# Two quantised FFNs around attention: the up*silu products go ahead of the rounding in each step

### Which function is being tuned?

```python
def _L0_ffn_ref(x, w_gate, w_up, w_down):          # H = 256, I = 704
    def fp4_quant_dequant(x):                       # blocks of 16 along the last dim
        xb = x.reshape(shape[:-1] + (shape[-1] // BLOCK, BLOCK))
        scale = jnp.max(jnp.abs(xb), axis=-1, keepdims=True) / 6.0
        scale = jnp.maximum(scale, jnp.float32(1e-12))
        xn = xb / scale
        idx = jnp.searchsorted(_MID, jnp.abs(xn))
        q = _GRID[idx] * jnp.sign(xn) * scale
        return q.reshape(shape)
    def fp4_linear(x, w):
        return jnp.einsum('bsk,nk->bsn', fp4_quant_dequant(x), fp4_quant_dequant(w))
    gate = fp4_linear(x, w_gate)
    y = fp4_linear(x, w_up)
    h = jax.nn.silu(gate) * y
    return fp4_linear(h, w_down)

x = x + 0.5 * _L0_ffn_ref(_layernorm(x), w_gate, w_up, w_down)
x = x + attention(_layernorm(x))                    # 16 heads of 16
x = x + 0.5 * _L0_ffn_ref(_layernorm(x), w_gate, w_up, w_down)
```

### What was edited?

In most steps TensorE does gate and up of tile i first, then turns z of tile i+1, projects tile i-3 down and turns h of tile i-2. VectorE does the products of tile i first (one half of them in the first steps) and then rounds z and h. ScalarE does both silus first. In the first FFN the add and the subtract on the down weights stand around the second half product of step 1, GpSimd scales them up ahead of the first h, all turns of them are in TensorE's step 2, and 12 spare matmuls stand there in place of 24. In the second FFN GpSimd's Newton steps for the norm are split: one ahead of the first h, two behind it. The last step of each FFN keeps the old order. The diff, cut to its core:

```diff
-    DOWN_ROUNDED, DOWN_TURNED = 0, 2
+    DOWN_ADDED, DOWN_ROUNDED, DOWN_TURNED = 1, 0, 2
+    EARLY_TO = NT - 1
     FILL, FILL_FROM, STATISTICS = 4, 3, 4
     Z_FROM = NQ
 
-    IDLE = {(2, "turn"): 12, (2, "gate_up"): 12}
+    IDLE = {(2, "turned"): 12}
...
     def gpsimd_step(self, pool, i):
+        if i == self.DOWN_ROUNDED:
+            self.down.scale_up(pool, self.nc.gpsimd)
         if i == self.STATISTICS:
             self.half_norm.newton(pool, 0, *self.NORMS[1], range(3))
-
-    def gpsimd_end(self, pool, i):
-        if i == self.DOWN_ROUNDED:
-
-            pool.wait_ge(self.h_step, self.h_steps + 1)
-            self.down.scale_up(pool, self.nc.gpsimd)
...
+    def products_first(self, i):
+
+        return 1 if i == 1 else 2 if 2 <= i < self.EARLY_TO else 0
+
     def scalar_mid(self, act, i):
-        if i == 1:
+        if i == self.DOWN_ADDED:
...
     def tensor_mid(self, pe, i):
         if i == self.DOWN_TURNED:
-            self.turn_down(pe, range(0, 2))
-
-    def tensor_early(self, pe, i):
-        if i == self.DOWN_TURNED + 1:
-            self.turn_down(pe, range(2, (PAIR + 1) // 2))
+            self.turn_down(pe, range((PAIR + 1) // 2))
...
-    def vector_mid(self, dve, i):
-        if i == 1:
-            self.down.add(dve)
-            self.down.subtract(dve)
+    def vector_mid(self, dve, i, half):
+        if i == self.DOWN_ADDED:
+            (self.down.add, self.down.subtract)[half](dve)
...
+                def gate_up_first(i, q, live):
+                    silu_half(i, 0, live)
+                    silu_half(i, 1, live)
+                    if i + 1 == lead.HELD:
+                        keep_h(i - TURN, live)
+                        front.magnitude_act(act, i + 2)
+                        front.keep_act(act, i + 1, ps_zT)
+                    else:
+                        if live(1):
+                            front.keep_act(act, i + 1, ps_zT)
+                        if live(2):
+                            front.magnitude_act(act, i + 2)
+                        if early_z(i, live):
+                            lead.wait_norm(act, i + 4)
+                            front.normalise_act(act, i + 4)
+                    lead.scalar_turned(act, i)
+                    magnitude_h(i, q)
+                    if late_z(i, live) and i + 3 in joined:
+                        lead.wait_norm(act, i + 3)
+                        front.normalise_act(act, i + 3)
+                    if i + 1 != lead.HELD and live(-TURN):
+                        keep_h(i - TURN, live)
+                    if late_z(i, live) and i + 3 not in joined:
+                        lead.wait_norm(act, i + 3)
+                        front.normalise_act(act, i + 3)
...
+                    first = lead.products_first(i)
+                    if first:
+                        dve.wait_ge(h_step, (i - 1) * H_STEPS + 4)
+                    for a in range(first):
+                        product(a)
+                    round_z = live(2) and i + 2 not in (lead.HELD, lead.SOONER)
+                    if i == lead.DOWN_ADDED:
                         front.add(dve, i + 2)
-                    if live(-1) and by_halves(i - 1):
-                        last_rounded(0)
-                        last_rounded(1)
-                    elif live(-1):
-                        dve.wait_ge(h_abs, i)
-                        nc.vector.scalar_tensor_tensor(out=hs[:, 1 - q, :], in0=hA[:, 1 - q, :], scalar=ROUNDER, in1=hs[:, 1 - q, :],
-                                                       op0=ALU.max, op1=ALU.add).then_inc(h_step, 1)
-                    if live(2) and i + 2 not in (lead.HELD, lead.SOONER):
                         front.subtract(dve, i + 2)
-                    if live(-1) and not by_halves(i - 1):
-                        dve.wait_ge(h_step, (i - 1) * H_STEPS + 7)
-                        if live(-2):
-
-                            dve.wait_ge(hq_ready, i - 1)
-                        nc.vector.scalar_tensor_tensor(out=hr[:], in0=hA[:, 1 - q, :], scalar=ROUNDER, in1=hs[:, 1 - q, :],
-                                                       op0=ALU.max, op1=ALU.subtract).then_inc(h_step, 1)
-                    lead.vector_mid(dve, i)
-                    for a in range(2 if live(0) else 0):
-                        dve.wait_ge(silu_done, 2 * i + a + 1)
-                        nc.vector.tensor_tensor(half(h, a), up[:, a], half(silu, a), ALU.mult).then_inc(h_step, 1)
-                        if by_halves(i) and a == 0:
-                            last_scaled(0)
+                        lead.vector_mid(dve, i, 0)
+                        product(1)
+                        lead.vector_mid(dve, i, 1)
+                        add_h()
+                        subtract_h()
+                    else:
+                        if round_z:
+                            front.add(dve, i + 2)
+                        if live(-1) and by_halves(i - 1):
+                            last_rounded(0)
+                            last_rounded(1)
+                        elif live(-1):
+                            add_h()
+                        if round_z:
+                            front.subtract(dve, i + 2)
+                        if live(-1) and not by_halves(i - 1):
+                            subtract_h()
+                        for a in range(first, 2 if live(0) else 0):
+                            product(a)
+                            if by_halves(i) and a == 0:
+                                last_scaled(0)
...
+                def gate_up_first(i, q, live):
+                    gate_up(i, q, live)
+                    if i + 1 == lead.HELD:
+                        turn_h(i - TURN, i + 1)
+                        project_down(i)
+                        pe.wait_ge(hT_kept, i - TURN + 1)
+                        front.turn(pe, i + 1, ps_zT)
+                        return
+                    if live(1):
+                        turn_z(i, live)
+                    lead.keep_busy(pe, i, "turned")
+                    lead.tensor_mid(pe, i)
+                    if live(-DOWN):
+                        project_down(i)
+                    turn_h(i - TURN)
+
                 def step(i, q, live):
-                    first = i == 0
-                    lead.keep_busy(pe, i, "turn")
-                    if live(1) and not first and i + 1 != lead.HELD:
+                    if lead.products_first(i) == 2:
+                        gate_up_first(i, q, live)
+                        return
+                    if live(1) and i != 0:
                         turn_z(i, live)
                     if live(0):
-                        lead.keep_busy(pe, i, "gate_up")
-                        lead.tensor_early(pe, i)
-                        pe.wait_ge(zT_kept, i + 1)
-                        if first:
-                            lead.wait_weights(pe)
-                        for a in range(2):
-                            if live(-1):
-
-                                pe.wait_ge(h_step, (i - 1) * H_STEPS + a + 1)
-                            for k in range(KD):
-                                for c in (a, 2 + a):
-                                    last = nc.tensor.matmul(ps_gu[:, c, 0:HW], zT[:, q, k * P:(k + 1) * P],
-                                                            m.w_guT[:, k, c * HW:(c + 1) * HW], start=(k == 0), stop=(k == KD - 1))
-                            last.then_inc(gu_done, 1)
-                            if first and a == 0:
-                                turn_z(i, live)
-                    if i + 1 == lead.HELD:
-                        turn_z(i, live)
-                    if live(0):
+                        gate_up(i, q, live)
                         lead.tensor_mid(pe, i)
                     if live(-TURN):
                         turn_h(i - TURN)
                     if live(-DOWN):
-                        lead.wait_down(pe, i - DOWN)
-                        down(i - DOWN)
+                        project_down(i)
...
+    EARLY_TO = NQ - 1
+
+    def products_first(self, i):
+
+        return 1 if i in (1, 2) else 2 if 3 <= i < self.EARLY_TO else 0
...
         if i == 0:
-            self.norm.newton(pool, 1, CHUNK, NQ, range(3))
+            self.norm.newton(pool, 1, CHUNK, NQ, (0,))
+
+    def gpsimd_end(self, pool, i):
+        if i == 0:
+            self.norm.newton(pool, 1, CHUNK, NQ, (1, 2))
```

More of the change, by code:

```diff
@@ L155, with take_steps @@
     SOONER = None
+    DOWN_ADDED = None
     def sync(self, sp):
         pass
-    def take_steps(self, h_step, steps):
-        self.h_step, self.h_steps = h_step, steps
+    def take_steps(self, h_made):
+        self.h_made = h_made
+    def products_first(self, i):
+        return 0
     def wait_down(self, pe, tile):
-        pass
-    def tensor_early(self, pe, i):
         pass
@@ L177, in scalar_mid, with scalar_turned @@
         pass
-    def scalar_end(self, act, i):
+    def scalar_turned(self, act, i):
         pass
@@ L838, in scale_down @@
```

(127 more changed lines are left out.)

11 lines of the change are left out of this document (5 added, 6 removed).

### Where does the old version spend its time?

One profiled execution on the slowest core, in us unless ns is written; L12 is line 12 of the kernel. 1 busy time (PEld: TensorE's weight loads), 2 busy tenths in 40 slices (PEclk: granted clock), 3 DMA queues, 4 the chain that ended last, 5 costly groups with the idle time before them and its releaser, 6 DMA issues. The chain is left out here.

```text
span 672.2 us, 9827 instructions; the slowest of 8 cores (667.5 to 672.2 us)
## 1 busy us (share of the span) xinstructions
PE 630.7 (94%) x3224; PEld 298.5 (44%) x3224; DVE 566.8 (84%) x1066; ACT 432.2 (64%) x818; POOL 153.5 (23%) x215
## 2 busy tenths in 40 slices
PE   0698999999899999999999999999999999998997
PEld 0575777777655433333223232333332223355675
DVE  5988978897559999999999998999999984688784
ACT  3544456685563577777777788777777777843432
POOL 3465455551043500000100100001001010126421
PEclk9999999999999999999999999999999999999999
DMA  8200000000046440300301203003000000000001
GB/s 241 75 2 5 0 1 0 1 0 1 1 123 163 119 95 1 72 9 1 72 9 31 50 1 73 8 2 71 9 2 4 7 1 9 1 1 0 1 16 48
DMA packets 16579, 22.30 MB, mean 33 GB/s; under 512 B 4112, under 2 KB 12816, under 8 KB 16400
## 3 DMA queue, kind: packets, MB, share of 16 engines
q1 hardware_dynamic: 16528, 21.67, 13.0%
HBM read 14.75 MB, written 5.77 MB: 31 GB/s over the span
## 5 line engine op out<-in xcount | busy, mean ns | idle before, releaser
L1681 DVE TENSOR_REDUCE row_max<-ps 128x1 f32<-128x512 f32 x512 | 323.3, 682 | 24.9 <-PE ps L1812 24.3
L1812 PE MATMUL ps<-K,Q 96*128 96x512 bf16 x512 | 191.8, 382 | 1.4 <-issue 0.9
L1899 PE MATMUL ps<-Q,K 99*128 99x512 bf16 x512 | 169.8, 379 | 0.2 <-ACT V L1631 0.2
L1660 ACT ACTIVATE y<-ps 128x512 f32<-128x512 f32 x256 | 131.9, 603 | 37.4 <-PE ps L1899 37.0
L1660 ACT ACTIVATE yT<-ps 128x512 f32<-128x512 f32 x256 | 132.0, 602 | 37.2 <-PE ps L1899 35.9
L1232 PE MATMUL ps<-w_ffn,zT 128*128 128x352 f32 x384 | 118.3, 460 | 5.3 <-DVE h_f L1095 3.8
L1812 PEld LDWEIGHTS ps<-K,Q 96*128 96x128 bf16 x512 | 49.4, 97 | 152.8 <-DVE row_max L1681 88.4
L1232 PEld LDWEIGHTS ps<-w_ffn,zT 128*128 128x128 f32 x384 | 71.1, 190 | 41.5 <-issue 3.3
L1899 PEld LDWEIGHTS ps<-Q,K 99*128 99x128 bf16 x512 | 49.6, 98 | 54.0 <-ACT y L1660 5.4
L1821 PE MATMUL ps<-yT,V 128*32 128x512 f32 x512 | 68.2, 605 | 0.5 <-ACT yT L1660 0.5
L1821 PE MATMUL ps<-y,V 128*32 128x512 f32 x512 | 68.2, 605 | 0.0
(11 more groups left out here) (150 smaller groups left out, 665.4 us busy)
## 6 DMA issues: line engine op xcount, KB each, us to landing
k_parts<-qk_part SPq DMA_DIRECT2D x24, 128.0 KB
K<-k_parts SPq DMA_DIRECT2D x7, 384.0 KB, 4.9
K<-k_parts SPq DMA_DIRECT2D x7, 256.0 KB, 5.9
q_parts<-qk_part SPq DMA_DIRECT2D x12, 128.0 KB
Q<-q_parts SPq DMA_DIRECT2D x16, 96.0 KB, 2.3
x_res<-in_x SPq DMA_DIRECT2D x2, 512.0 KB, 10.4
x_res<-in_x SPq DMA_DIRECT2D x1, 1024.0 KB, 13.2
Q<-q_parts SPq DMA_DIRECT2D x16, 64.0 KB, 2.1
```

The lines of the kernel that those rows point to most:

```text
L1660: nc.scalar.activation(probs[(DUO * n + c // 2) % PROBS][:, c % 2 * 512:(c % 2 + 1) * 512], ps_s[:, c], ACT.Exp, scale=float(DH) ** -0.5). ...
L1681: nc.vector.tensor_reduce(mx[:, r % SLOTS, kb, t:t + 1], ps_b[:, bank, :], AX.X, ALU.max).then_inc(bank_free, 1)
L1812: nc.tensor.matmul(ps_b[:, bank, :], Q[g % SLOTS][0:PRODUCTS, of * P:(of + 1) * P], K[g % SLOTS][0:PRODUCTS, at:at + 512], start=True, sto ...
L1899: nc.tensor.matmul(ps_s[:, c], K[g % SLOTS][:, e * S + kt * P:e * S + (kt + 1) * P], Q[g % SLOTS][:, at:at + 512], start=True, stop=True). ...
```

### How long did it take before?

| | before |
|---|---|
| time, median of 3 runs | 672.81 us (672.48 to 673.24) |
| profiled execution | 674.2 us |
| its span, slowest core | 672.2 us |
| spans of the 8 cores | 667.5 to 672.2 us |
| PE busy | 630.7 us (94%) |
| DVE busy | 566.8 us (84%) |
| ACT busy | 432.2 us (64%) |
| POOL busy | 153.5 us (23%) |
| granted TensorE clock, every core | 1.000 |

### What happened to the run time?

New time over old: 0.992, so faster.

The changed kernel takes 667.40 us (median of 4 runs, 666.93 to 668.18) against 672.81 us: the ratio is 0.992, with a 95% interval of 0.9907 to 0.9934, that is 5.4 us gained (4.4 to 6.3). On another chip the same kernel took 667.12 us against 672.77 us, ratio 0.9917 (0.9898 to 0.9936). On the chips of the experiments some executions ran longer, because part of the chip was granted a lower clock; the times and ratios from here on leave those out.

The account below looks back on a forecast made before the run. TensorE was taken to set the steady pace, with gains only where gate and up wait for products at each FFN's start. 672.8 - 2.7 (first FFN) - 3.0 (second) = 667.1 us, 8 times in 10 between 664.3 and 670.8 us.

Parts of the forecast that it names:

- In the steady stretch TensorE is full: From 69.5 to 170 us: TensorE, busy for 100.35 of 100.50 us, sets the pace; an earlier product buys nothing.
- First FFN: gate and up of tile 2 start near 44.5 us: First FFN's start: tile 2 near 44.5 us instead of 51.75, tile 3 near 57.5 instead of 61.73; about 4 us gained.
- The spare matmuls: First FFN, 39.8 to 69.5 us: named only as part of TensorE's 26.85 busy us, without a size.
- 1.3 us of the first FFN's 4 are given back at the norm of tile 8: First FFN: later Newton steps may make products of tile 6 hold tile 7 by about 1 us; 2.7 us kept.
- Second FFN: 3 us gained by tile 4: Second FFN's start: tile 3 near 614.2 us, tile 4 near 623.2 instead of 626.38; about 3 us gained, which stay.
- The sum: Whole kernel: 672.8 less 2.7 for the first FFN and 3.0 for the second gives 667.1 us.
- The way to slower: Steady stretch: VectorE's rounding behind ScalarE costs 0.4 us a step, 8 us over 20 steps; near 675 us; slower 0.07.

### Why was the prediction right, and where two of its terms were not?

The kernel was forecast at 667.1 us and took 667.40, but in part by luck: one term of the sum was too small and another too large.

The main cause of the 5.4 us: at the start of each FFN, TensorE no longer waits for up times silu. In the first FFN VectorE made these products of tile 1 behind an add and a subtract on the down weights; now gate and up of tile 2 follow those of tile 1 without a gap, and gate and up of tile 3 start 5.3 us earlier. The number that shows it: with nothing but these products put behind the add and the subtract again, TensorE waited 4.18 us, its clock fell behind the wait, which cost 1.5 to 3.1 us more, and the kernel took 675.1 us against 667.1 us on the same chip. In the second FFN waits of 0.88 and 1.44 us for products are gone. With the second FFN alone in its old order it took 75.4 us against 73.9; no run tells apart what the products, TensorE's new order and the split Newton steps (GpSimd's steps for the norm) do in it.

- *In the steady stretch TensorE is full, so earlier products buy nothing there.* Right. It is busy for 100.10 of 100.50 us after, 100.35 of 100.50 before, and the lead doesn't grow there.
- *First FFN: gate and up of tile 2 start near 44.5 us, those of tile 3 near 57.5 us, about 4 us gained.* The first was right (10.85 us behind tile 0, which is 44.7 us on the old trace). The second was 1.1 us too late: tile 3 starts 5.3 us earlier. A part is the subtract on the down weights. The forecast took it at the 2.69 us of the old trace, in which it ran beside a GpSimd multiply of h (46.92 to 49.68 us); in the changed kernel it takes 1.62 us (the first two rows below are of the kernel before, the third of the changed one). The scaled weights were ready at 50.85 us and TensorE turned them from 51.49, so another 1.07 us would have held it up by some 0.4 us (an estimate). The forecast gives no terms for the way from there to tile 3, so the other 0.7 us stay open.
- *The spare matmuls (matmuls without a use, there to keep TensorE busy) had no term in the forecast, which only named them.* About half of the 5.3 us come through them. TensorE's idle time between tile 1 and tile 4 fell by 2.4 us, and 2.84 us of spares went. The two go together: with 12 spares fewer the kernel before started gate and up of tile 2 at the same place and took 676.3 us against 673.8 (its clock fell on the longer wait), and with all 24 spares the changed kernel started gate and up of tile 3 2.8 us later. Fewer spares are needed because the wait that they bridged is gone, and dropping them pays because nothing else now holds TensorE there.
- *1.3 us of the first FFN's 4 are given back at the norm of tile 8, and 2.7 are kept.* Mis-sized. 0.25 us went by gate and up of tile 7, and 0.31 us more by the end of the first FFN; 4.74 us are left, 2.0 more than forecast. The Newton steps do hold VectorE up (3.09 us idle for z of tile 8), but little of it reaches TensorE, and the old kernel already paid a part: gate and up of tile 7 start 9.08 us behind those of tile 6, in the old kernel 8.83, where an undisturbed step of this kind takes 8.49.
- *Second FFN: 3 us gained by tile 4, which stay, since TensorE is full behind it.* This step failed: behind gate and up of tile 7 TensorE isn't full. The gain was 4.08 us at gate and up of tile 4 and 3.76 us at tile 7, but only 1.48 us at the end. With the second FFN alone in the old order it took 75.4 us against 73.9. In the last step the rounding of h comes ahead of the products again, and the step before it, with products first, hands over its scaled h later: the scaling starts 1.7 us after gate and up of tile 7 (643.09 us against 641.37), where before it started 0.2 us ahead of them (650.70 against 650.91). The last products, scales and roundings follow late, and TensorE waits 1.60 and 0.66 us with nothing left to fill in. With the step before the last in the old order too, only the wait of 0.18 us of the kernel before was left and the 2.3 us came back, but 1.6 us of them went at the change of orders, where a new wait of 1.37 us for a copy stands.
- *The sum, 2.7 + 3.0 = 5.7 us gained.* The FFNs gained 4.74 + 1.48 = 6.22 us; the forecast had 2.0 too little in one and 1.5 too much in the other. That the time was met so closely is luck: two terms missed in opposite directions.
- *The way to slower, VectorE's loop falling behind TensorE's pace.* It didn't come: VectorE is busy for 88.02 of 100.50 us, and TensorE for 100.10.

The subtract on the down weights, with the GpSimd multiply beside it, in the kernel before, and then in the changed one (core 0):

```profile
46.92 2.76 POOL L1167 TENSOR_TENSOR h_quantised<-h_rounded_f,h_scale_f 128x704 f32<-128x704 f32 x1
48.47 2.69 DVE L134 SCALAR_TENSOR_TENSOR V<-V 128x1408 f32<-128x1408 f32 x1
```

```profile
45.99 1.62 DVE L134 SCALAR_TENSOR_TENSOR V<-V 128x1408 f32<-128x1408 f32 x1
...
85.97 0.42 DVE L812 TENSOR_REDUCE z_amax<-z 128x16 f32<-128x256 f32 x1 [3.09 <-ACT z L768]
```

The last row is VectorE's idle time for z of tile 8. The wait of 1.60 us at the end of the second FFN is read on VectorE and ScalarE of core 0 of the changed kernel:

```profile
643.09 0.89 DVE L1194 TENSOR_TENSOR h_scaled_f<-h_f,h_inv_f 128x704 f32<-128x704 f32 x1
...
645.76 0.89 DVE L1120 SCALAR_TENSOR_TENSOR h_rounded_f<-h_abs_f,h_scaled_f 128x704 f32<-128x704 f32 x1
...
646.57 0.52 DVE L1108 TENSOR_TENSOR h_f<-ps,silu_f 128x352 f32<-128x352 f32 x1
...
649.41 0.50 ACT L979 ACTIVATE h_abs_f<-h_scaled_f 128x352 f32<-128x352 f32 x1 [2.64 <-DVE h_scaled_f L1085]
...
649.81 0.78 ACT L998 COPY hT<-ps 128x768 f32<-128x768 f32 x1
650.69 0.74 PE L1246 MATMUL ps<-ident,h_quantised 128*128 128x128 f32 x5 [1.60 <-issue]
```

The scaled h of tile 6 ends at 643.98 us and its rounding at 646.65, and the first half product of tile 7 stands behind that (646.57; in the kernel before it was made 3.3 us behind the start of gate and up of tile 7, here 5.2 us). ScalarE's magnitude of that half stands ahead of the copy of hT in its program, so the copy ends at 650.59, and TensorE's next turn of h starts at 650.69. The profile puts that wait down to "issue"; by the order of the rows and by the semaphore that TensorE waits for in front of this turn, ScalarE ended it, one row above. Ahead of the 0.66 us TensorE stood in the same way, until GpSimd had the second half of h of tile 7 ready (654.97 us, the turn at 655.08).

### What carries over to other kernels?

A bounded engine's first tiles are where the order on the other engines can pay: put what frees its buffers ahead of all that nobody waits for yet, and ask again for each filler matmul whether the wait that it bridged is still there. Where a pipeline changes its order between steps, price the step on either side of the change and the last tiles by themselves, since work put off in one step is found again where there is no steady load to hide it. A duration from a trace may hold a wait for another engine: before it goes into a sum, look at what ran beside it.

### What did the runs show of the hardware?

A GpSimd operation can hold up one of VectorE. VectorE's subtract in the rounding of h (L1120) takes 0.89 us as a rule, and 3.16 us here, where it starts 0.76 us behind a GpSimd multiply and ends 0.75 us behind it (core 0, changed kernel):

```profile
47.68 3.17 POOL L139 TENSOR_TENSOR heads<-V,w_scale 128x1408 f32<-128x1408 f32 x1 [1.57 <-DVE V L134]
48.44 3.16 DVE L1120 SCALAR_TENSOR_TENSOR h_rounded_f<-h_abs_f,h_scaled_f 128x704 f32<-128x704 f32 x1
```

By the Trainium skill, page "SBUF — State Buffer", section "SBUF: two separate sides", a VectorE operation with two inputs in SBUF and a GpSimd operation that reads SBUF take turns at one pair of ports, each for a whole instruction. The trace agrees: VectorE's operation ended 0.75 us behind GpSimd's, little less than the 0.89 us that it takes as a rule.

TensorE's clock falls on a wait of some 4 us. With waits of 4.15 and 4.18 us for products the mean granted clock of the 4 us in which TensorE went on was 0.66 and 0.62, a mix of full and half speed (2.4 and 1.2 GHz), and gate and up of one tile took 6.4 us on these cores, and up to 8.2 us on others, in place of 4.9. It can also fall behind a shorter one: in the profile of the changed kernel core 4 alone ran the first half of gate and up of tile 0 of the second FFN, behind a wait of 1.18 us, in 4.30 us, where the other cores took 2.60 us, and that made it the slowest core:

```profile
586.30:589.50 3.20, 3.19 (x6) 1.96 (x7) 2.20 (x5) 2.63 (x4) 2.43 (x3) 0.55 0.00 0
```

The same 1.7 us were lost there by one core in the profiles of three experiments (the second FFN in the old order, 24 spare matmuls, the step before the last of the second FFN in the old order), and by none in the other three and in the kernel before; what decides it wasn't tried.

A third value, 0.81, came on the chip of four of the experiments without a wait. On core 0 of the kernel with the second FFN in the old order it stood from about 43 to 58 us, and again from about 69 to 84 us:

```profile
45.00:49.00 4.00, 4.00 (x15) 2.55 (x14) 3.96 (x4) 0.73 (x2) 2.43 (x2) 0.81 0.01 2
49.00:53.00 4.00, 4.00 (x32) 3.94 (x31) 3.83 (x6) 1.53 (x5) 2.48 (x3) 0.81 0.00 0
```

TensorE is busy for all of both stretches. By the end of the first FFN it cost each core of this kernel 0.8 to 4.2 us (142.9 to 146.3 us against 142.1). On the chip of the other two experiments there was no such short stretch, but cores 2 and 3 of one execution had 0.81 for all of 200 to 330 us, in attention, with TensorE busy for 129.7 of the 130 us. By the Trainium skill, page "TensorE: Matmul & The Clock Gate", section "Seeing it yourself", a limit on peak current can hold a die at 13/16 of the clock, which is 0.81; the trace agrees with the value. But it ended here after 15 us, while TensorE stayed busy, and in the profile of the kernel before all eight cores had 1.00, with TensorE of the slowest core busy for 94% of the time; no run here shows the cause.
